# A transformer layer on eight cores: the first pair's attention rows made by the projection instead of by transfers, and other orders at start and end

**Profile.** How to read it: one execution, slowest core, us unless ns; L and a number is a source line. 1 busy time by engine, 2 the same in 40 slices (tenths; PEclk the granted TensorE clock), 3 DMA queues, 4 the chain that set the end, 5 groups by cost and what they waited for, 6 DMA issues and landing times.

```text
span 165.6 us, 4461 instructions; the slowest of 8 cores (162.5 to 165.6 us)
## 1 busy us (share of the span) xinstructions
PE 151.0 (91%) x1874; PEld 106.2 (64%) x1874; DVE 119.8 (72%) x215; ACT 95.8 (58%) x142; POOL 24.4 (15%) x36
## 2 busy tenths in 40 slices
PE   0699799999999999999999999999999999979950
PEld 0258455656666566565665666666799999969930
DVE  4130699988899999999999899805069779158753
ACT  3137000588889787788887967999752464222100
POOL 8919600032033000000000000110001100001000
PEclk9999999999999999999999999999999999999998
DMA  4699695233120000000000000000150000710000
GB/s 96 171 284 226 155 192 117 65 96 95 21 79 6 0 6 0 4 0 4 4 0 4 0 4 0 4 6 0 31 229 0 4 2 2 201 52 4 0 32 32
DMA packets 6675, 9.25 MB, mean 56 GB/s; under 512 B 1104, under 2 KB 4016, under 8 KB 6656
## 3 DMA queue, kind: packets, MB, share of 16 engines
q1 hardware_dynamic: 6560, 8.77, 20.1%
q0 software_dynamic: 96, 0.20, 0.5%
HBM read 6.30 MB, written 0.28 MB: 40 GB/s over the span
## 4 chain that ended last, share of the span: by engine, by line
PE 70%; DMA 11%; issue 8%; ACT 5%; DVE 2%; POOL 1%; SPq 1%; POOLq 0%; DVEq 0%
PE psO L477 21%; PE wide L459 14%; PE wide L440 11%; PE psO L413 7%; DMA share_in<-share_scratch 4%; DMA xT_sb<-xT 3%; ACT probs L662 3%; PE wide L575 3%; PE wide L577 2%; PE wide L576 2%; DMA QX<-q_parts 2%; PE wide L609 2%; PE psM L493 2%; PE psM L499 2%; PE wide L400 1%
## 5 line engine op out<-in xcount | busy, mean ns | idle before, releaser
L768 DVE TENSOR_REDUCE maxima<-wide 128x2 f32<-128x1024 f32 x64 | 77.4, 1222 | 11.0 <-PE wide L440 10.2
L662 ACT ACTIVATE probs<-wide 128x1024 f32<-128x1024 f32 x64 | 65.6, 1025 | 17.1 <-PE wide L459 15.8
L477 PE MATMUL psO<-probs,VX 128*32 128x128 f32 x1024 | 41.0, 278 | 0.3
L440 PE MATMUL wide<-KX,QX 32*128 32x512 f32 x128 | 31.4, 486 | 1.5 <-DMA QX<-q_parts 1.1
L477 PEld LDWEIGHTS psO<-probs,VX 128*32 128x32 f32 x1024 | 24.2, 109 | 13.2 <-issue 10.7
L459 PE MATMUL wide<-QX,KX 32*128 32x256 f32 x256 | 32.1, 328 | 0.0
L459 PEld LDWEIGHTS wide<-QX,KX 32*128 32x128 f32 x256 | 18.9, 183 | 11.1 <-issue 9.1
L730 ACT ACTIVATE silu_sb<-wide 128x512 f32<-128x512 f32 x16 | 9.6, 599 | 20.1 <-PE wide L577 16.3
L575 PE MATMUL wide<-x1T_hi,w_hi 128*128 128x256 f32 x64 | 20.3, 317 | 0.0
L577 PE MATMUL wide<-x1T_hi,w_lo 128*128 128x256 f32 x64 | 18.0, 281 | 0.0
L576 PE MATMUL wide<-x1T_lo,w_hi 128*128 128x256 f32 x64 | 18.0, 281 | 0.0
(11 more groups left out here) (92 smaller groups left out, 107.4 us busy)
## 6 DMA issues: line engine op xcount, KB each, us to landing
w_in<-w SPq DMA_DIRECT2D x8, 256.0 KB, 4.0
share_in<-share_scratch SPq DMA_DIRECT2D x2, 768.0 KB, 6.6
w_sb<-w SPq DMA_DIRECT2D x8, 128.0 KB, 4.8
KX<-k_parts SPq DMA_DIRECT2D x6, 128.0 KB, 3.9
KX<-k_parts SPq DMA_DIRECT2D x3, 256.0 KB, 3.8
xT_sb<-xT SPq DMA_DIRECT2D x2, 256.0 KB, 4.1
share_in<-share_scratch SPq DMA_DIRECT2D x2, 256.0 KB, 4.9
QX<-q_parts SPq DMA_DIRECT2D x3, 128.0 KB, 4.0
```

What stands on the lines that cost most here:

```text
L440: last = nc.tensor.matmul(target[:, head * BANK:(head + 1) * BANK], QX[rows, at, token:token + P], KX[rows, at, half * BANK:(half + 1) * B ...
L477: last = nc.tensor.matmul(psO[at:at + VCOLS, pg % 2 * P:(pg % 2 + 1) * P], VX[:, j * KT + k, 2 * pair + head, :], probs[:, n % PBUF, head ...
L662: nc.scalar.activation(probs[:, n % PBUF].rearrange("p h t -> p (h t)"), wide[buffer_of("scores", n)][:, :], ACT.Exp, scale=SCALE).then_in ...
L768: nc.vector.tensor_reduce(maxima[:, pg % 2, half, :, tile], wide[buffer_of("maxima", m)][:, :].rearrange("p (h k) -> p h k", h=2), AX_X, A ...
```

**Timings so far.**

- median of the runs: 166.57 us
- the profiled execution's own time: 167.66 us
- its span, slowest core (core 1): 165.6 us
- spans of all cores: 162.5 to 165.6 us
- granted TensorE clock, all cores: 0.987 to 0.996
- PE busy: 151.0 us (91%)
- PEld busy: 106.2 us (64%)
- DVE busy: 119.8 us (72%)
- ACT busy: 95.8 us (58%)
- POOL busy: 24.4 us (15%)

**Task.**

```python
# x: (4, 1024, 128) f32, 16 heads of 8, 8 experts of 256, 2 taken
x = layernorm(x + attention(x, w_qkv, w_out))      # softmax(q k^T / sqrt(8)) v, then w_out
x = layernorm(x + experts(x, router_w, w13, w2))
# experts: softmax of logits, top 2 of 8, weights made to sum to 1,
#          y = sum of weight * (silu(gate) * up) @ w2
```

**Patch.** The rows of the first pair (depth 0 of QX and KX) no longer come from transfers: the weights are spread over the rows by ACT, a projection gives every row the full value, ACT rounds it with a sign and a bias for each row (`lift`), and DVE adds. The full projections of q, k and V become "late" ones, in steps 1, 2, 3, 5 and 6 of the maxima, with the subtraction on POOL; their rows are transferred by SP alone, those of depth 1 ahead of the first shift, the others behind it. x and the weights are loaded in another order. AHEAD is 8, the maxima are turned two steps sooner after their last unit, the 32 zero products are gone and the zeros stand in the steps from -1 on, and in the last products with V. In the expert stage routing and shares of the second group stand one place earlier, the last expert's product is made directly in the turned form, and the root's correction has one operation less. Cut to its core:

```diff
-ROW_GROUPS = [(0, 1), (1, 2), (2, 4)]
-AHEAD = 10
-TURN_AFTER = 2
-IDLE_FIRST, IDLE_STEP, IDLE_MORE = 32, 6, 3
+ROW_GROUPS = [(1, 2), (2, 4)]
+AHEAD = 8
+TURN_AFTER = 0
+IDLE_STEP, IDLE_MORE = 6, 3
+IDLE_FROM = -1
+LATE_AT = [1, 2, 3, 5, 6]
+IDLE_AGAIN, IDLE_LAST = ENTRIES - AHEAD - LAG, 2
+LATE = [("q", 0), ("k", 0), ("k", 1), ("v", 0), ("v", 1)]
...
+        FIRST = [(QX[:, 0, :], psO[:, :], 0, 0), (KX[:, 0, 0:BANK], psM[:, :], 1, 0), (KX[:, 0, BANK:S], wide[1][:, 0:BANK], 1, 1)]
...
         @block.sync
-            sp.dma_start(wqkv_sb[:, E:2 * E], w_qkv[:, E:2 * E]).then_inc(wqkv_in[1], 16)
             sp.dma_start(xT_sb[:, 0:BANK], xT[:, 0:BANK]).then_inc(x_in[0], 16)
-            sp.dma_start(wqkv_sb[:, 0:E], w_qkv[:, 0:E]).then_inc(wqkv_in[0], 16)
+            sp.wait_ge(qk_in, 16)
+            sp.wait_ge(x_in[0], 16)
             sp.dma_start(xT_sb[:, BANK:S], xT[:, BANK:S]).then_inc(x_in[1], 16)
...
+            for t in Q_TERMS:
+                lay_q(sp, 0, t)
+            for t in K_TERMS:
+                lay_k(sp, 0, t)
             for pg in range(PGS):
                 load_shift(pg)
+                if pg == 0:
+                    for t in Q_TERMS:
+                        lay_q(sp, 1, t)
+                if pg == 1:
+                    for t in K_TERMS:
+                        lay_k(sp, 1, t)
+                if pg == 2:
+                    for e in range(2, WBUF):
+                        load_expert(e)
...
         @block.gpsimd
-            for t in Q_TERMS:
-                lay_q(pool, 0, t)
+            def low_part(i):
+                pool.wait_ge(part_high, i + 1)
+                pool.wait_ge(late_read, i + 1)
+                nc.gpsimd.tensor_tensor(parts_of(i, 1), late_x[:, i, :], parts_of(i, 0).bitcast(F32), ALU.subtract).then_inc(part_low, 1)
...
         @block.tensor
-            pe.wait_ge(part_low, 3)
-            idle_products(IDLE_FIRST, psO[:, 0:G])
             for n in range(-AHEAD, ENTRIES + LAG):
...
+                if n + AHEAD in LATE_AT:
+                    project_late(LATE_AT.index(n + AHEAD))
+                if n == IDLE_FROM:
+                    pe.wait_ge(zero_ready, 1)
+                    pe.wait_ge(late_read, len(LATE))
-                if n < LAG:
+                if IDLE_FROM <= n < LAG:
                     idle_products(IDLE_STEP, psO[:, 0:G])
...
                 elif n < IDLE_UNTIL:
                     idle_products(IDLE_MORE, psO[:, pg % 2 * P:(pg % 2 + 1) * P], adds=True)
+                elif n >= IDLE_AGAIN:
+                    idle_products(IDLE_LAST, psO[:, pg % 2 * P:(pg % 2 + 1) * P], adds=True)
...
+                if f == 6:
+                    route(1)
                 if f < STEPS:
                     up(f)
-                if f == 6:
-                    route(1)
-                if f == NX:
+                if f == NX - 1:
                     turn_shares(1)
-            turn_y(1)
+            last_down()
...
         @block.scalar
+            act.dma_start(w_qk_sb[:, :, :].rearrange("p k c -> p (k c)"), w_qkv[:, 0:2 * E]).then_inc(qk_in, 16)
+            for which in range(2):
+                rows = w_rows_sb[:, which, :].rearrange("p (s r) -> p s r", r=STRIDE)
+                nc.scalar.copy(rows[:, :, 0:TERMS], w_qk_sb[:, which, 0:SLOTS * D].unsqueeze(2)
+                               .to_broadcast([P, SLOTS * D, TERMS])).then_inc(rows_spread, 1)
+            def lift_first(i):
+                act.wait_ge(projected, i + 1)
+                scale, bias = signs("q" if i == 0 else "k")
+                nc.scalar.activation(lift[:, i, :], FIRST[i][1], ACT.Identity, scale=scale, bias=bias).then_inc(lifted, 1)
+            def read_late(j):
+                act.wait_ge(late_projected, j + 1)
+                ...
+                    nc.scalar.copy(parts_of(j, 0), late_bank(j)[:, :]).then_inc(part_high, 1)
+                    nc.scalar.copy(late_x[:, j, :], late_bank(j)[:, :]).then_inc(late_read, 1)
...
-                if f == NX:
+                if f == NX - 1:
                     copy_shares(1)
-                if f == 7:
+                if f == 6:
                     router_exps(1)
...
         @block.vector
+            def lay_first(i):
+                rows, source, _, _ = FIRST[i]
+                dve.wait_ge(lifted, i + 1)
+                nc.vector.tensor_tensor(rows, source, lift[:, i, :].bitcast(F32), ALU.add).then_inc(first_laid, 1)
...
                     find_max(m)
+                    if m == 0:
+                        lay_first(2)
```

More of the change, by code:

```diff
@@ L82, in slot_of @@
 def slot_of(pair):
-    quad, odd = divmod(pair, 2)
-    return 2 * (quad % 2), 2 * (quad // 2) + odd
+    return (0, 2, 2, 0)[pair % 4], pair // 2
 def head_columns():
@@ L93, in head_columns @@
         for head in range(2):
-            head_at[slot + head, at] = 2 * pair + head
-    return [head_at[slot, at] * D + d for half in range(0, DEPTH, 2) for slot in range(SLOTS) for d in range(D) for at in range(half, half + 2)]
+            head_at[at, slot + head] = 2 * pair + head
+    depths = [(0, 1), *ROW_GROUPS]
+    return [head_at[at, slot] * D + d for first, last in depths for slot in range(SLOTS) for d in range(D) for at in range(first, last)]
 def rows_of_heads():
-    return [[float(row // SLOT), float(row % SLOT)] for row in range(P)]
+    signs = [[0.0] * SIGNS for _ in range(P)]
+    for slot in range(SLOTS):
+        signs[slot * SLOT + TERMS][3] = -1.0
+        for d in range(D):
+            for t in range(TERMS):
+                row = slot * SLOT + d * STRIDE + t
+                signs[row][0] = -float(Q_PART[t])
+                signs[row][2] = -float(K_PART[t])
+    return signs
+LATE = [("q", 0), ("k", 0), ("k", 1), ("v", 0), ("v", 1)]
+LATE_PARTS = 3
 def fill_order():
@@ L162, in post_ln_block @@
         expert = sb("expert", [P, NX])
-        wqkv_sb = sb("wqkv_sb", [P, 3 * E])
+        w_qk_sb = sb("w_qk_sb", [P, 2, E])
+        w_rows_sb = sb("w_rows_sb", [P, 2, P])
+        w_v_sb = sb("w_v_sb", [P, E])
+        lift = sb("lift", [P, 3, BANK], F32R)
+        late_x = sb("late_x", [P, LATE_PARTS, BANK])
         wout_sb = sb("wout_sb", [P, E])
@@ L223, in post_ln_block @@
         psY = [wide[2][:, g * BANK:g * BANK + G] for g in range(GROUPS)]
-        y_turned_in = [psM, psO]
-        wqkv_in, x_in = [sem(f"{name}_weights_in") for name in "qkv"], [sem(f"x_in{i}") for i in range(2)]
-        head_rows_in = sem("head_rows_in")
+        y_turned_in = [[psM[:, t * P:(t + 1) * P] for t in range(GT)], [psO[:, 0:P], wide[0][:, 0:P]]]
+        qk_in, v_in, signs_in = sem("qk_in"), sem("v_in"), sem("signs_in")
+        weights_cleared, rows_spread = sem("weights_cleared"), sem("rows_spread")
+        x_in = [sem(f"x_in{i}") for i in range(2)]
         weights_in, xres_in = sem("weights_in"), sem("xres_in")
@@ L233, in post_ln_block @@
         zero_ready = sem("zero_ready")
+        projected, lifted, first_laid = sem("projected"), sem("lifted"), sem("first_laid")
+        late_projected, late_read = sem("late_projected"), sem("late_read")
         q_cleared, kx_cleared = sem("q_cleared"), sem("kx_cleared")
-        projected, v_projected, v_kept = sem("projected"), sem("v_projected"), sem("v_kept")
         part_high, part_low = sem("part_high"), sem("part_low")
@@ L258, in post_ln_block, with late_bank, parts_of, signs @@
         out_ready, out_stored = sem("out_ready"), sem("out_stored")
-        SPLITS = [(k_parts[:, :, 0:BANK], wide[0][:, 0:BANK]), (k_parts[:, :, BANK:S], wide[0][:, BANK:2 * BANK]), (q_parts[:, :, :], psO[:, :])]
-        K_SPLITS, ALL_SPLITS = 2, 3
+        FIRST = [(QX[:, 0, :], psO[:, :], 0, 0), (KX[:, 0, 0:BANK], psM[:, :], 1, 0), (KX[:, 0, BANK:S], wide[1][:, 0:BANK], 1, 1)]
+        def late_bank(j):
+            return (psO, psM, psO, psO, psM)[j]
+        def parts_of(i, part):
+            kind, half = LATE[i]
+            return q_parts[:, part, :] if kind == "q" else k_parts[:, part, half * BANK:(half + 1) * BANK]
+        def signs(kind):
+            first = 0 if kind == "q" else 2
+            return signs_sb[:, first:first + 1], signs_sb[:, first + 1:first + 2]
         part_ready = [part_high, part_low]
-        def lay_rows(engine, i, t, tile, parts, part, splits, laid):
+        def lay_rows(engine, i, t, tile, parts, part, chunks, laid):
             first, last = ROW_GROUPS[i]
@@ L270, in lay_rows @@
             rows = tile[t:t + 1, first:first + 1, :].bitcast(F32)
[L271 to L275, removed]
+            depths = last - first
+            source = parts[first * SLOTS * D:, part, :].bitcast(F32)
+            engine.wait_ge(part_ready[part], chunks)
+            engine.dma_start(bass.AP(rows.tensor, rows.offset, [[STRIDE * DEPTH * columns, P // STRIDE], [columns, depths], [1, columns]]),
+                             bass.AP(source.tensor, source.offset, [[pitch, SLOTS * D * depths], [1, columns]])).then_inc(laid[i], 16)
         def lay_q(engine, i, t):
```

(142 more changed lines are left out.)

47 lines of the change are left out of this document (23 added, 24 removed).

**Predicted.** At the start DVE, ACT and PE wait for data, then DVE's maxima pace steps at 1.20 us. Sum: 166.6 - 10.2 + 0.9 + 1.5 - 2.6 = 156.2, stated as 156.5 us; range 153.0 to 160.5.

**Outcome.** The kernel now needs 4.3% less time.

The changed kernel takes 159.25 us (median of 4 runs, 159.17 to 159.33), the kernel before 166.57. The ratio of the two is 0.9567, with a 95% interval of 0.9544 to 0.959. By the medians 7.3 us are gone, by the ratio 7.2, where the forecast had 10.1. The ratio leaves out slow executions, which the kernel before had in two of its four (170.23 and 180.06 us) and the changed kernel in none.

A forecast was written before the change was run, and what follows sets the result against it.

The forecast's parts named there:

- an earlier start: Before the first scores: they move from 29.55 to about 19.3 us, minus 10.2, as first-pair rows no longer wait for transfers.
- The first product at 8.0 us: Start: data at 4.1, spreading 0.4, two projections 2.05, lift 0.59, addition 0.69; first product at about 8.0 instead of 17.55.
- First scores 11.3 us behind the first product: Lead steps: step 8 needs transferred rows, POOL subtracts by 14.6, issue and landing some 4.5, so first scores at about 19.3.
- 2.4 us given back in the loop: Attention loop: 0.9 for two maxima steps among PE-bound steps, 1.5 for zero products in the last ten products with V.
- the 0.9 that it gave to two more steps with maxima: Attention loop: two maxima steps now lie among the PE-bound steps, 2 x 0.43 = 0.9 us given back.
- 2.6 us won at the end: Expert stage and end: 1.7 from second-group shares one expert step earlier, 0.9 from shorter last product, copy and turn.
- The way to the other side: Early PE-bound scores: without 32 zero products PE runs at half clock while SP's rows arrive late; some 8 us back, 165.

**Why the forecast was right in its direction and too large in its size.**

What was forecast: 156.5 us in a range of 153.0 to 160.5, by an earlier start (10.2 us), less 2.4 given back in the attention loop, and 2.6 won at the end. What was measured: 159.25 us, a gain of 7.3 by the medians; in the traces of the slowest core 8.3, less 2.2, and 2.0, together 8.1.

The main cause of the gain is the start. The rows of the first pair come straight from a projection with repeated weights and no longer from transfers, so the first product of queries and keys stands at 10.14 us instead of 17.55, and the first Exp, with the maxima eight instead of ten steps ahead, at 21.77 instead of 30.10. With the late projections put ahead of the first step and the first product made to wait for transferred rows again, the kernel took 168.67 us, 1% more than before the change: on its slowest core the first Exp came 7.7 us later than in the changed kernel and the end 9.7 us later, of which 2.0 go with a clock granted at 0.50 behind an emptier start.

Such reversals can't be added up. This one cost 9.4 us, a lead of ten steps 7.3, the old order of the expert stage 4.2, together far more than the gain, as in each of them the slowest core lost clock as well. The other order of loads and the root's shorter correction weren't tried alone.

Step by step:

- **The first product at 8.0 us: this step failed.** It took a row of the trace before, two instructions of a projection in 2.05 us, for two projections. It is one: a product of full f32 is two instructions here (the three projections of q and k are six), and the two that the first product needs took 3.8 us at the lower level of the clock, 1.2 GHz. That is 1.7 us more than forecast. The lift with its scale and bias took 0.78 us instead of 0.59, and the spread weights were ready at 4.72 instead of 4.5. At the higher level the price would have been nearly right: with zero products ahead, one core ran its projections in 1.0 to 1.1 us each and had its first product at 8.29.
- **How the miss of 2.75 us adds up.** Too little in the forecast were the 2.1 us of the first product, 0.6 at the end, and 0.8 by which the medians show less gain than the two traces. The other way went 0.2 on the way to the first scores, 0.2 in the loop, and the 0.3 by which the forecast had rounded its sum of 156.2 up.
- **First scores 11.3 us behind the first product, when the transferred rows of K have landed: the size came out (11.1), partly by luck.** The first scores don't need these rows, as they stand ahead of the first products that do. In the changed kernel the projections of V made TensorE take 1.52 us a step, and ACT's copy of V and six zero products ended the wait. With the zeros of the step before the first scores left out, the path was the one of the forecast up to the queue, late keys, POOL's subtraction, the rows on SP, and then the shift behind them in the same queue; first scores at 20.92, time 158.95 us. POOL ended its subtractions 8.2 us behind the first product, where the forecast had 6.6, and the transfers landed in 2.0 to 2.5 us, where it had 4.5 from issue to landing: two errors that nearly cancel.
- **2.4 us given back in the loop: measured 2.2.** Without the two zero products in each of the last ten products with V the kernel takes 157.82 us, so they cost 1.4; the forecast had 1.5. The other 0.8 us lie near the 0.9 that it gave to two more steps with maxima, but with the lead of ten put back only 0.5 came back there, on a core that kept its clock. What the rest is stays open.
- **2.6 us won at the end, 1.7 by earlier shares and 0.9 by the last product: measured 1.2 and 0.8 on the slowest core.** Its wait for the second group's shares fell from 4.37 to 1.52 us. Over all cores the stage and the end won 0.6 to 2.1 us. With the old order back alone the kernel took 163.43 us, 4.2 more: on its slowest core the wait was 5.16 us and the granted clock fell to 0.67 behind it, while another core waited 4.88 and kept its clock. The forecast had the wait and not the clock.
- **The way to the other side, half clock because the early zero products are gone, 165 us: it didn't come, but it is near.** No core of the changed kernel has a mean granted clock under 0.99. With a lead of ten instead of eight three of eight cores were granted 0.50 from 24 us on for some 12 us, and the kernel took 166.54 us, as much as before the change. On a core that kept its clock the two steps cost 1.6 us: 2.0 in front, less the 0.5 in the last steps.

**What to carry to other kernels.**

Before a row's mean is used as the price of one operation, count how many instructions the source line makes for it; a product of full f32 was two here. When a start is shortened, look at how densely TensorE is busy in it: a version that leaves it thinner can lose more to the clock on one core than all its steps are worth, and the slowest of eight cores is the time. Zero products that "keep the engine busy" should each be taken out once: of the two sets that were taken out here one cost 0.3 us, the other 1.4, and neither held the clock. And when a step of a forecast says that something waits for data, look in the program for the order in which the engine comes to it.

**What the runs showed of the hardware.**

- The granted clock of the profile reads 1.00 in the first 10 us, where a 128 x 512 f32 projection takes 1.9 to 2.1 us against 1.0 to 1.1 later. Zero products from 1.06 to 4.2 us brought the higher level forward on seven of eight cores, and not on the eighth; which cores stayed behind changed from one execution to the next.
- The same program on eight cores can lose the clock on a few of them only, in both dies: with the lead of ten, spans of 158.7 and 164.3 us stood side by side in one execution, although TensorE was busy about 5.9 of 8 us ahead of the fall on either kind of core.
- The spread between cores shrank from 3.1 us to 0.5 with the change, and came back (157.5 to 161.6) with the old order of the end alone.
